# Attention in a four-layer kernel: value products ahead of the next score products in TensorE's order

### Which function is being tuned?

```python
def _L0_attn_ref(x, Wq, bq, Wk, bk, Wv, bv, gamma):
    q = (x @ Wq.T + bq).reshape(B, M, H, dqk)
    k = (x @ Wk.T + bk).reshape(B, M, H, dqk)
    v = (x @ Wv.T + bv).reshape(B, M, H, dv)
    scores = jnp.einsum('bmhd,bnhd->bhmn', q, k) / math.sqrt(dqk)
    scores = jnp.where(scores >= 0, scores, 0.2 * scores)
    beta = jax.nn.softmax(scores, axis=-1)
    out = jnp.einsum('bhmn,bnhd->bmhd', beta, v).reshape(B, M, C)
    return gamma * out + x

x = x + _L0_attn_ref(_layernorm(x), ...)
x = x + _L0_ffn_ref(_layernorm(x), ...)    # 64 experts, 6 of them per token
x = x + _L1_attn_ref(_layernorm(x), ...)   # table lookup
x = x + _L1_ffn_ref(_layernorm(x), ...)    # 8 experts, 2 of them per token
```

### Which lines change?

In the loop over the pairs, the value products of the pair two back are issued ahead of the score products of the pair two ahead. Nothing else differs.

```diff
             scores(0)
             scores(1)
             for u in range(N_PAIRS):
                 shifted(u)
+                if u >= 2:
+                    values(u - 2)
                 if u + 2 < N_PAIRS:
                     scores(u + 2)
-                if u >= 2:
-                    values(u - 2)
```

### What did one profiled run look like?

One profiled execution on the slowest core, in us unless ns is written; L12 is line 12 of the kernel. 1 busy time (PEld: TensorE's weight loads), 2 busy tenths in 40 slices (PEclk: granted clock), 3 DMA queues, 4 the chain that ended last, 5 costly groups with the idle time before them and its releaser, 6 DMA issues.

```text
span 892.3 us, 17477 instructions
## 1 busy us (share of the span) xinstructions
PE 692.6 (78%) x5975; PEld 410.1 (46%) x5975; DVE 632.3 (71%) x1392; ACT 447.3 (50%) x606; POOL 431.6 (48%) x668
## 2 busy tenths in 40 slices
PE   4789999999999999967988999006355651899991
PEld 3322223222322333334887999003223421899991
DVE  6889999999899989875566754138787663344441
ACT  3568888888888888821443444002011011455550
POOL 4110002262245226566666776577777753255552
PEclk9889999999999999979999999555555555899996
DMA  8999999999999301172787665211221110233336
GB/s 244 283 283 283 316 284 401 313 302 306 300 310 312 123 1 41 34 174 74 215 249 228 166 176 149 55 52 50 56 59 49 56 49 26 38 51 50 49 47 153
DMA packets 83478, 142.90 MB, mean 160 GB/s; under 512 B 10736, under 2 KB 75728, under 8 KB 81888
## 3 DMA queue, kind: packets, MB, share of 16 engines
q1 hardware_dynamic: 57744, 118.07, 44.5%
q0 software_dynamic: 12784, 17.40, 8.5%
q10 hardware_dynamic: 12864, 6.33, 2.5%
HBM read 116.57 MB, written 101.34 MB: 244 GB/s over the span
## 4 chain that ended last, share of the span: by engine, by line
PE 57%; POOL 11%; DVE 10%; issue 7%; DMA 7%; ACT 6%; SPq 2%; POOLq 0%; DVEq 0%
PE PS L630 13%; PE PS L948 8%; PE PS L615 8%; PE PS L604 7%; POOL GB L1313 6%; DMA XP<-slots_scratch 4%; PE PS L958 4%; ACT PB L1057 3%; PE PS L792 3%; POOL slots_scratch L1255 3%; PE PS L779 2%; PE PS L781 2%; PE PS L767 2%; DVE X L1729 1%; ACT PS L1052 1%
## 5 line engine op out<-in xcount | busy, mean ns | idle before, releaser
L1569 DVE TENSOR_SCALAR PS<-PS 128x1024 f32<-128x1024 f32 x244 | 289.7, 1227 | 14.9 <-PE PS L604 10.7
L1057 ACT ACTIVATE PB<-PS 128x1024 f32<-128x1024 f32 x224 | 227.8, 1025 | 48.8 <-PE PS L615 42.2
L630 PE MATMUL PS<-PB,VS 128*32 128x256 f32 x2048 | 164.2, 393 | 0.1
L1255 POOL DMA_INDIRECT slots_scratch<-XN,slot x96 | 93.6, 975 | 52.8 <-ACT PB L1057 29.3
L1313 POOL DMA_INDIRECT GB<-y_scratch,slotc x96 | 92.1, 960 | 37.3 <-issue 28.6
L604 PE MATMUL PS<-QS,KP 64*128 64x512 bf16 (+1 forms) x576 | 99.4, 361 | 10.6 <-ACT PB L1057 6.0
L615 PE MATMUL PS<-QM,KP 64*128 64x512 bf16 (+1 forms) x576 | 100.8, 365 | 1.5 <-DVE PS L1569 1.3
L1356 POOL DMA_INDIRECT sums_scratch<-YO,XG x39 | 60.9, 1561 | 59.4 <-DVE YO L1921 58.1
L948 PE MATMUL PS<-XTT,WB 128*128 128x128 f32 x624 | 78.0, 280 | 0.0
L948 PEld LDWEIGHTS PS<-XTT,WB 128*128 128x128 f32 x624 | 74.8, 197 | 0.1
L615 PEld LDWEIGHTS PS<-QM,KP 64*128 64x128 bf16 x576 | 25.2, 93 | 103.7 <-issue 50.4
(11 more groups left out here) (281 smaller groups left out, 1305.5 us busy)
## 6 DMA issues: line engine op xcount, KB each, us to landing
y_scratch<-YP SPq DMA_DIRECT2D x80, 128.0 KB, 2.2
slots_scratch<-slots_scratch SPq DMA_DIRECT2D x1, 8768.0 KB
W0GU<-in_w0gu SPq DMA_DIRECT2D x1, 6144.0 KB, 103.8
XP<-slots_scratch ACTq DMA_DIRECT2D x80, 64.0 KB, 2.8
XP<-slots_scratch SPq DMA_DIRECT2D x80, 64.0 KB, 2.6
W1GU<-in_w1gu SPq DMA_DIRECT2D x8, 512.0 KB, 4.0
W0D<-in_w0d SPq DMA_DIRECT2D x1, 3072.0 KB, 16.8
XG<-slots_scratch SPq DMA_DIRECT2D x39, 68.5 KB, 2.0
```

The lines of the kernel that those rows point to most:

```text
L630: last = mm(PS[32 * j:32 * j + 32, at:at + HALF], VS[:, n, g * HG + j, :], PB[u // 2 % 3][:, 2 * (j % 2) + j // 2, q], start=(n == 0 and h ...
L1057: A(PB[u // 2 % 3][:, 2 * hp:2 * hp + 2, :], pair_banks(u).rearrange("p (j q) -> p j q", j=2), ACT.Exp).then_inc(sem("exp_done"), 1)
L1255: gp.indirect_dma_start(slots0_dram.rearrange("b p d -> (b p) d"), bass.IndirectOffsetOnAxis(ap=slot0[:, t, k:k + 1], axis=0), XN[:, t, 0: ...
L1569: TS_(pair_banks(u), pair_banks(u), 4.0, 0.0, ALU.mult, ALU.max).then_inc(sem("relu_done"), 1)
```

### How fast was the old version?

| what | before |
|---|---|
| median of three runs | 894.73 us |
| the profiled execution's own time | 894.53 us |
| its span in the trace | 892.3 us |
| TensorE (PE) busy | 692.6 us, 78% |
| VectorE (DVE) busy | 632.3 us, 71% |
| ScalarE (ACT) busy | 447.3 us, 50% |
| relu passes on DVE (L1569) | 244, mean 1227 ns |
| exponentials on ACT of full width (L1057) | 224, mean 1025 ns |
| in the stretch 67 to 112 us of 45 us: PE, DVE, ACT busy | 44.63, 44.15, 38.49 us |

### Did it help?

Change in run time: +2.5%.

| what | before | after |
|---|---|---|
| median | 895.55 us (10 runs, 891.93 to 904.2) | 918.65 us (10 runs, 914.66 to 922.28) |
| ratio | | 1.0248, 95% interval 1.0212 to 1.0285 |
| span of the profiled execution | 892.3 us | 914.4 us |
| first to last value product in the trace | 53.1 to 378.7 = 325.6 us | 54.1 to 401.7 = 347.6 us |
| stretch 67 to 112 us: PE, DVE, ACT busy | 44.63, 44.15, 38.49 us | 44.13, 42.45, 35.47 us |

The change made the kernel 23.1 us slower. In the profiled executions 22.0 us of it lie between the first and the last value product of the attention stage. The last value product is 23.0 us later, the last instruction 22.1 us: what follows is moved and changes by under 1 us.

A forecast was written before the change was run, and what follows sets the result against it. It took VectorE's relu passes to pace the old order at 2.40 us per two pairs, and a 2.54 us chain plus 0.05 release to replace them; 18 us added to 894.7 gave 913, stated as 912, 8 in 10 between 902 and 922.

The forecast's parts named there:

- the wait of the value products for an exponential: Even pairs' values wait for the previous pair's exponential, now with score products behind them; expected done just in time.
- The chain and its terms: Attention stage, TensorE and VectorE: scores to relu 0.44, relu 1.21, shifted to values 0.32, values to scores 0.57, release 0.05 us.
- The release: Handover from VectorE to TensorE after the relu, estimated at some 0.05 us per turn of the chain.
- two steps that were borrowed from the old order: Shifted to values taken as scores to values, 0.32 us; values to scores taken as values to shifted, 0.57 us.
- The sum: Attention stage: 0.14 to 0.19 us more per two pairs, 128 times, gives 18 to 24 us; 18 counted.
- part is taken up where VectorE has router work between passes: Attention stage: router work between relu passes absorbs part of the 18 to 24 us, so 18 was counted.
- VectorE sets the pace of before: Attention stage, old order: VectorE idles only 7.9 us between 67 and 335 us; two relu passes make the 2.40 us.
- The end moves in full: After attention: what follows waits for its output, so the whole 18 us reaches the end, 894.7 to 913 us.
- The other side: filling TensorE's wait: Values fill TensorE's 0.1 us wait per pair; at most 7.9 us return, about 890 us; faster by over 0.5%: 0.05.

### Why the time came out as predicted, and which steps were off

The main cause of the 23.1 us is a chain between TensorE and VectorE that the change lengthens until it sets the pace. Score products must be followed by a relu before the shifted products of that pair can run; with the value products moved ahead of the next score products, the chain is scores to relu 0.43, relu 1.23, release 0.06, shifted to values 0.32, values to the next scores 0.57 us. It turns once per two pairs in 2.61 us, where two pairs took 2.40 before. In the old order the next score products can start 0.23 us after the shifted ones, so the same chain adds up to 0.43 + 1.23 + 0.06 + 0.23 = 1.95 us there, and had 0.45 to spare. Shown three ways:

- The relu's length is a term of it. With the relu cut to 768 of 1024 columns (0.97 us a pass), the new order took 891.23 us and the old 893.68 us, ratios 0.9928 (0.9891 to 0.9965) and 0.9958 (0.9929 to 0.9986) to the kernel before. With the full relu the new order had cost 2.5%.
- It closes over pairs of one parity. With the values first only at odd pairs the kernel took 914.95 us, only at even pairs 921.01 us; 18.6 and 24.7 us more than the kernel before beside them, each about the whole cost, with 2.61 and 2.62 us a turn. A cost for each changed pair would have given about 907 us in both.
- It isn't the wait of the value products for an exponential. Outside the last two rounds only those of even pairs wait for the pair before's, and the kernel that changed the odd pairs alone kept four fifths of the cost and the whole 2.61 us a turn. In the trace after, the value products start 0.32 us after the shifted ones, just as in the old order they start 0.32 us after the score products, whether the wait in between is put down to the exponential or to "issue".

Point by point:

**The chain and its terms.** The prediction added 0.44 + 1.21 + 0.32 + 0.57 + 0.05 = 2.59 us at most; it is 2.61. The terms that were small are the relu and the release. The prediction took 1.21 us for the relu from seven passes in a row, 8.44 / 7. That is the distance between passes, set by the pace of before; a pass lasts 1.23. The release, estimated at 0.05, is 0.06. The two steps that were borrowed from the old order (shifted to values as scores to values, values to scores as values to shifted) came out to the hundredth.

**The sum.** 128 turns at 0.21 us more are 27 us, 3.4 for each stretch of 32 pairs. The stage grew by 22.0. From the first value product of one stretch to that of the next, the first stretch grew by 3.5 us, the three others without router work by 3.1 each (38.7 to 41.8), the three with router work by 2.1 each (44.1 to 46.1), and the last, whose final pairs have another shape, by 3.0. So the prediction was right that part is taken up where VectorE has router work between passes: those stretches lack 1.3 us each of the 3.4. They took 5.4 us more than the others before the change too, so other waits had lengthened some of their turns already; no run here takes these apart. The prediction had 18 to 24 us and counted 18, so it took the turn 0.02 to 0.07 us too short and then chose the low end. The time, 918.65 us, lies 6.65 us above the 912 and inside 902 to 922.

**"VectorE sets the pace of before."** This step was wrong. VectorE is drawn as busy for 44.15 of 45 us, but it was not what held the pace. With its passes cut to 768 of 1024 columns, 0.25 us shorter each, in the old order the stage stayed at 325.4 us (325.6 before). The trace before shows it too. First a pass in the steady stretch, then three passes behind router work, whose scores had been there for some time (start us, us):

```profile
91.65 1.23 DVE L1569 TENSOR_SCALAR PS<-PS 128x1024 f32<-128x1024 f32 x1
165.32 3.48 DVE L1569 TENSOR_SCALAR PS<-PS 128x1024 f32<-128x1024 f32 x3
```

The first starts 0.43 us after its score products (91.21), the same 0.43 as a pass that was waiting, and ends at 92.88, 0.33 us before its shifted products start (93.21), where the release takes 0.06. The three in a row start 1.13 us apart, (3.48 - 1.22) / 2, and at that distance two pairs take 2.26 us. What holds the old order is a chain through ScalarE: from the shifted products of a pair 0.43 to its exponential, 1.02, 0.06 to the score products that reuse its buffer, 0.32 to the values, 0.57 to the shifted products two pairs on, 2.40 us. The sum did not depend on this, as it took the 2.40 from the trace; a forecast for a faster relu would have failed on it.

**The end moves in full.** It did: 23.0 us at the last value product, 22.1 at the last instruction, 23.1 in the medians.

**The other side: filling TensorE's wait.** The prediction's strongest way to a faster kernel was that the value products fill TensorE's wait for the exponential ahead of the scores. That wait did nearly vanish (at the weight loads of the score products 39.8 us before, 2.6 after, between 67 and 335 us), but the score products came no earlier for it: they start 0.89 us after the shifted products ahead of them, against 0.23 to 0.40 before. TensorE waits for the relu instead.

### What carries over to other kernels?

When two engines hand one buffer back and forth, write down the closed chain: each step from start to start, the work that the in-order queue puts between them, and the number of pairs that one turn serves. Moving work ahead of the instruction that feeds the other engine puts that work into the chain, even if it adds nothing to TensorE's own work: here 0.66 us, of which 0.45 fitted under the old pace. Work with slack belongs behind it. And a busy share near 100% does not say that an engine sets the pace. See whether its passes start as soon as they are fed and end well before they are needed: here VectorE was busy for 44.15 of 45 us, and 0.25 us off each of its passes gained nothing in the stage.

### What did the runs show of the hardware?

**Value products of narrow outputs run beside each other.** Four heads, each with a 32-column output in its own 32 partitions, take 0.57 us as a group, from its start to that of the next products. Split into two groups of two heads, with other products between, each takes 0.55, and the kernel went from 896.34 to 1030.0 us. The Trainium skill, "TensorEngine Tiling (Array Packing)", Key Properties, says that such tiles work independently and in parallel, and that a change of tiling mode drains TensorE. The trace agrees with the first, by the 0.55 us for two heads and 0.57 for four. For the second, score products that follow shifted products in the same form start 0.23 us after them, value products (another form) 0.32 us after; that fits a drain but no run here isolates it. In this kernel, such a group is better left whole.

**A VectorE pass can start before the trace's end of the last.** Relu passes of 128x1024 last 1.22 to 1.23 us each, yet three with nothing to wait for take 3.48 us together, 1.13 us from start to start. So the mean duration and the busy share both overstate what the engine needs.

**Most of the time won in one stage was lost in the next, where TensorE's granted clock was lower.** With the short relu the new order ended the attention 7.8 us earlier than the old one (370.5 against 378.3 us), but the span was only 1.2 us shorter. The first expert product of the second layer (L767) came 7.5 us earlier (412.5 against 420.0), the last weight load of that line 2.3 us earlier (550.6 against 552.9). Stretches of like work, old order with short relu (us, busy time of the engines with counts, then granted clock, DMA share, GB/s):

```profile
380.00:412.00 32.00, 24.68 (x102) 14.06 (x101) 23.73 (x84) 6.18 (x11) 21.89 (x25) 0.84 0.57 140
412.00:440.00 28.00, 19.89 (x152) 18.14 (x150) 13.67 (x32) 7.06 (x19) 17.28 (x52) 0.94 0.57 164
470.00:550.00 80.00, 78.04 (x702) 77.52 (x703) 50.28 (x131) 36.99 (x99) 59.58 (x199) 1.00 0.67 185
```

and the new order with short relu:

```profile
372.00:405.00 33.00, 25.67 (x104) 14.17 (x102) 24.46 (x85) 6.57 (x11) 22.63 (x27) 0.84 0.56 137
405.00:432.00 27.00, 21.43 (x151) 20.06 (x150) 13.16 (x31) 6.79 (x18) 16.95 (x52) 0.81 0.59 171
462.00:542.00 80.00, 75.82 (x654) 75.35 (x653) 47.76 (x125) 35.01 (x93) 56.62 (x188) 0.96 0.65 179
```

The work and the busy share ahead of them are nearly alike, yet the granted clock is 0.81 against 0.94 where the experts begin, and 0.96 against 1.00 later, a mix of the 1.2 and 2.4 GHz levels. Why the clock fell in one and not in the other is not shown, and it need not be the order: the profiled execution is the slowest of its kernel's six, with 0.856 over the whole, and the quickest, 888.87 us, was granted 0.865. The medians of the two kernels lie 2.45 us apart, also less than the 6.2 us by which the stage is shorter.
